# Twenty-seven TensorE products whose result nothing reads, and VectorE's late factors six tiles earlier

## The chip, the cores and the metric

The kernel runs on one core of one Trainium2 chip. The metric is the device time of one execution in microseconds (us), and a version is judged by the median of several executions. The engines are named as in the profile: PE is TensorE (PEld its weight loads), DVE is VectorE, ACT is ScalarE, POOL is GpSimd and SP issues the DMAs.

## The reference

The input `x` has 8 sequences of 1024 tokens of 512 channels, which is 64 tiles of 128 tokens. The kernel computes a layer of two residual steps:

```python
x = x + attn(layernorm(x))            # causal linear attention, 16 heads, two dense projections
x = x + ffn(layernorm(x))

def ffn(h):                           # h is 8192 x 512
    x_scale = max(abs(h).max() / 127, 1e-5)          # one number for the whole tensor
    q = clip(round(h / x_scale), -128, 127)          # int8
    return (q @ weight_int8.T) * x_scale * weight_scale.T + bias
```

What matters here is `x_scale`: it is the largest absolute value over all tiles of the second layernorm, so nothing of the second step can be quantised before the last tile of the first step is done.

## The kernel before

**Phase one** (lines 241 to 1682) walks over the 64 tiles in a software pipeline that is written out by hand for each engine. Its last work on TensorE is `project_out(N - 1)` (L728): twelve 512-column products for the last tile. VectorE then adds the residual of that tile (L1335) and, in `last_moments` (L1382 to L1403), makes its mean, variance, maximum and minimum, and with the help of ScalarE and GpSimd the largest value of each of the 128 rows, `row_max`.

**Phase two** (lines 1685 to 1949) begins with TensorE turning `row_max` from a column into rows (L1801, an f32 transpose into `acc[0]`). VectorE reduces that to one maximum (L1855), makes `x_scale` and its inverse, and the factors of the first 16 tiles (`affine`, L1863). After that every tile t goes through the same six steps:

- ScalarE scales it to int16, `scale_tile` (L1829, tile `u`);
- VectorE casts it to bf16, `quantise` (L1907, `xq`);
- TensorE transposes it in four 128x128 pieces (L1783, `tp`), and ScalarE copies that out of PSUM, `turn_out` (L1838, `xq_t`);
- TensorE multiplies, `multiply`: four 512-column products against `ffn_w` (L1793) and one that adds the bias (L1798, `fb_parts` against `one_row`);
- VectorE multiplies by the output factors, `scale_back` (L1916, `y`), and GpSimd adds the residual (L1766), after which SP stores the tile.

TensorE issues transpose(t) ahead of multiply(t - 1). VectorE issues quantise(t) ahead of scale_back(t - 2), since `BACK` is 2, so scale_back(0) stands behind quantise(2). The 64 tiles run as four rounds of 16, `RING` being 16. All engines issue strictly in the order of their code; semaphores connect them.

In the first round VectorE has some work of its own between the tiles: `split_inverse` and `fill_row` at t = 0 (which make `one_row`, read by the first bias product), `scale_columns` at t = 1, and `late_affine` (L1868 to L1873) at t = 8, which makes the factors of tiles 16 to 63. ScalarE waits for those when it begins the second round:

```python
if i == 1 and t == 0:
    act.wait_ge(affine_ready, 3)
```

PSUM in phase two is eight banks, `tp[0..3]` and `acc[0..3]`. `acc[1]`, which the change writes, is first read behind multiply(1), whose first product clears it.

Of the kernel before, what the change touches and what calls it, by code (L numbers as in the profile page):

```python
# [30 lines left out]
def build(nc, x, qkv_wt, qkv_b, qk_b, out_wt, out_b, ffn_wt, ffn_scale, ffn_bias, out):  # L31
# [62 lines left out]
    with ExitStack() as top:  # L94
        def sem(name):
            return top.enter_context(nc.semaphore(name))

        def buf(stack, name, shape, dt=F32):
            return stack.enter_context(nc.sbuf_tensor(name, shape, dt))
# [3 lines left out]
        ident_bf = buf(top, "ident_bf", [P, P], BF16)  # L103
# [11 lines left out]
        ffn_w = buf(top, "ffn_w", [P, EC, E], BF16)  # L115
# [10 lines left out]
        RING = 2 * CB  # L126
# [18 lines left out]
        ffn_w_ready = sem("ffn_w_ready")  # L145
# [1539 lines left out]
        with ExitStack() as two:  # L1685
# [4 lines left out]
            def seen(i, t):  # L1690

                return i * RING + (t + 1)
# [17 lines left out]
            acc = [two.enter_context(nc.psum_tensor(f"acc{i}", [P, E], F32)) for i in range(DEEP)]  # L1710


            def rounds(eng, body):

                for i in range(ROUNDS):
                    body(i, i == 0, i == ROUNDS - 1)
# [57 lines left out]
            @block.tensor  # L1774
            def _(pe):
                def transpose(i, t, first):

                    pe.wait_ge(xq_ready, seen(i, t))
                    if not (first and t < DEEP):

                        pe.wait_ge(xq_t_ready, seen(i, t - DEEP))
                    for k in range(EC):
                        mm = pe.transpose(tp[t % DEEP][:, k, :], xq[:, t % DEEP, k * P:(k + 1) * P], ident_bf[:, :])  # L1783
                    mm.then_inc(tp_ready, 1)

                def multiply(i, t, first):

                    pe.wait_ge(xq_t_ready, seen(i, t))
                    if not (first and t < DEEP):

                        pe.wait_ge(y_ready, seen(i, t - DEEP))
                    for k in range(EC):
                        pe.matmul(acc[t % DEEP][:, :], xq_t[:, t % DEEP, k, :], ffn_w[:, k, :], start=(k == 0), stop=False)  # L1793
                    if first and t == 0:

                        pe.wait_ge(bias_step, BIAS_STEPS)
                        pe.wait_ge(select_step, SELECT_STEPS)
                    pe.matmul(acc[t % DEEP][:, :], one_row[:, :], fb_parts[:, :], start=False, stop=True).then_inc(acc_ready, 1)  # L1798

                pe.wait_ge(row_max_ready, 1)  # L1800
                pe.transpose(acc[0][:, 0:P], row_max[:, 0:1].to_broadcast([P, P]), ident[:, :]).then_inc(rows_turned, 1)  # L1801
                pe.wait_ge(ffn_w_ready, 2)
                LAG = 1

                def body(i, first, last):
                    for t in range(RING):
                        transpose(i, t, first)
                        if not (first and t < LAG):
                            multiply(i, t - LAG, first)

                rounds(pe, body)
                for t in range(RING - LAG, RING):
                    multiply(ROUNDS - 1, t, False)
# [39 lines left out]
            def _(dve):  # L1853
# [11 lines left out]
                def late_affine():  # L1865

                    late = slice(EARLY, N)
                    dve.scalar_tensor_tensor(out=rstd_and_shift[:, 1, late], in0=all_stats[:, late, 0], scalar=-1.0,  # L1868
                                             in1=rstd_and_shift[:, 0, late], op0=ALU.mult, op1=ALU.mult).then_inc(moments_step, 1)
                    dve.tensor_scalar(affine[:, :, RING:EARLY], rstd_and_shift[:, :, RING:EARLY], inv_scale[:, 0:1], None,  # L1870
                                      ALU.mult).then_inc(affine_ready, 1)
                    dve.wait_ge(moments_step, 17)
                    dve.tensor_scalar(affine[:, :, late], rstd_and_shift[:, :, late], inv_scale[:, 0:1], None,  # L1873
                                      ALU.mult).then_inc(affine_ready, 1)
# [8 lines left out]
                def split_inverse():  # L1883
                    select(dve.tensor_copy(inv_parts[:, 0:1], inv_scale[:, :]))
                    select(dve.tensor_tensor(inv_left[:, :], inv_scale[:, :], inv_parts[:, 0:1], ALU.subtract))
                    select(dve.tensor_copy(inv_parts[:, 1:2], inv_left[:, :]))
                    select(dve.tensor_tensor(inv_left[:, :], inv_left[:, :], inv_parts[:, 1:2], ALU.subtract))

                def fill_row():

                    dve.wait_ge(part_of_ready, 1 + len(BIAS_PARTS))
                    select(dve.tensor_copy(inv_parts[:, 2:3], inv_left[:, :]))
                    select(dve.tensor_tensor(inv_own[:, :], inv_parts[:, :], part_of[:, :], ALU.mult))
                    select(dve.tensor_reduce(inv_sum[:, :], inv_own[:, :], AX.X, ALU.add))
                    select(dve.tensor_scalar(one_row[:, :], ident[:, :], 0.0, inv_sum[:, 0:1], ALU.mult, ALU.add))
                    assert m[0] == SELECT_STEPS

                def scale_columns():
                    dve.tensor_scalar(dq[:, :], w_safe[:, :], x_scale[:, 0:1], None, ALU.mult).then_inc(dq_ready, 1)

                def quantise(i, t, first):

                    dve.wait_ge(u_ready, seen(i, t))
                    if not (first and t < DEEP):

                        dve.wait_ge(tp_ready, seen(i, t - DEEP))
                    dve.tensor_copy(xq[:, t % DEEP, :], u[:, t % DEEP, :]).then_inc(xq_ready, 1)  # L1907

                def scale_back(i, t, first):


                    dve.wait_ge(acc_ready, seen(i, t))
                    if not (first and t < DEEP):

                        dve.wait_ge(res_ready, seen(i, t - DEEP))
                    dve.tensor_tensor(y[:, t % DEEP, :], acc[t % DEEP][:, :], dq[:, :], ALU.mult).then_inc(y_ready, 1)  # L1916


                BACK = 2

                def body(i, first, last):
                    for t in range(RING):
                        if first and t == 0:
                            split_inverse()
                        quantise(i, t, first)
                        if first and t == 0:
                            fill_row()
                        if first and t == 1:
                            scale_columns()
                        if first and t == RING // 2:  # L1930
                            late_affine()
                        if first and t == BACK:
                            dve.wait_ge(dq_ready, 1)
                        if not (first and t < BACK):
                            scale_back(i, t - BACK, first)

                rounds(dve, body)
                def last_tile(i, t):

# [38 lines left out]
```

## Time and profile before

| | |
|---|---|
| median of 3 runs | 1085.88 us (1086.0, 1083.85, 1085.88) |
| the profiled execution, its own time | 1084.26 us |
| its span, first to last instruction | 1082.4 us |
| mean granted TensorE clock | 0.995 |
| PE busy | 1044.3 us (96% of the span) |
| POOL, DVE, ACT busy | 867.3, 810.4, 729.8 us (80, 75, 67%) |
| chain that ended last | PE 90%, DVE 4%, POOL 2%, ACT 2% |

The time of the execution is 1.9 us longer than the span, for what lies before the first and after the last instruction. TensorE works at 0.995 of its full clock on average. The granted clock is 1.00 at full speed (2.4 GHz) and 0.50 at its lower level (1.2 GHz). In this document "start to start" means the distance between the starts of two neighbouring instructions; the duration in a row of TensorE is longer than that, since its instructions overlap in its pipeline.

### The profile page before, as it was taken

The page shows a single profiled execution, that of the slowest core. Times are in us where ns is not written, and L with a number is a line of the kernel's source. Part 1 is how long each engine was busy: PE and PEld are TensorE (multiplying, and loading weights), DVE is VectorE, ACT ScalarE, POOL GpSimd, SP SyncE. Part 2 cuts the span into 40 slices and gives each one's busy share as a digit, 9 for nine tenths or more (in the row PEclk, how much of TensorE's full clock was granted, in tenths as well). Part 3 has the DMA queues.
Part 4 walks back from the last instruction along what each step waited for, and adds up shares of the span by engine and source line. Part 5 has one row for each costly group of instructions (what it writes and reads, how often), then busy time and mean ns, then how long its engine had stood idle before and what let it go on. Part 6 is the DMA issues. An engine that isn't in the chain of part 4 may idle for free.

```text
span 1082.4 us, 29201 instructions
## 1 busy us (share of the span) xinstructions
PE 1044.3 (96%) x10695; PEld 778.0 (72%) x10708; DVE 810.4 (75%) x1603; ACT 729.8 (67%) x1320; POOL 867.3 (80%) x1094
## 2 busy tenths in 40 slices
PE   5889999999999999999999999999999999996998
PEld 3677777777777777777777877777777777763554
DVE  6677777778877877777777777877777777697776
ACT  6676666776666666666666666666667667654997
POOL 3397887888878887878788887888788878893998
PEclk9999999999999999999999999999999999998999
DMA  7223333333333333333333333333333333233995
GB/s 272 60 60 98 89 89 99 87 87 83 98 87 90 91 98 99 89 86 83 91 91 87 91 91 91 89 99 96 91 87 82 89 91 94 49 113 108 374 396 213
DMA packets 74976, 120.69 MB, mean 112 GB/s; under 512 B 16465, under 2 KB 16977, under 8 KB 74834
## 3 DMA queue, kind: packets, MB, share of 16 engines
q1 hardware_dynamic: 74304, 118.29, 37.3%
q8 instruction: 86, 1.41, 0.6%
q10 hardware_dynamic: 530, 0.54, 0.2%
q14 instruction: 56, 0.46, 0.1%
HBM read 36.97 MB, written 31.46 MB: 63 GB/s over the span
## 4 chain that ended last, share of the span: by engine, by line
PE 90%; DVE 4%; POOL 2%; ACT 2%; issue 1%; DMA 1%; ACTq 0%; SPq 0%; DVEq 0%; POOLq 0%
PE unit L647 28%; PE unit L660 14%; PE misc L728 14%; PE sc L696 5%; PE acc L1793 5%; PE o_st L784 4%; PE o_st L750 3%; PE o_st L759 3%; PE misc L714 2%; PE unit L630 2%; PE unit L680 2%; PE o_st L764 2%; PE tp L1783 1%; PE acc L1798 1%; DVE w_lo L1491 1%
## 5 line engine op out<-in xcount | busy, mean ns | idle before, releaser
L647 PE MATMUL unit<-xt_hi,w_hi 128*128 128x256 f16 x1000 | 273.2, 273 | 5.9 <-DVE w_lo L1491 2.5
L647 PE MATMUL unit<-xt_hi,w_lo 128*128 128x256 f16 x1000 | 273.2, 273 | 0.0
L647 PE MATMUL unit<-xt_lo,w_hi 128*128 128x256 f16 x1000 | 273.2, 273 | 0.0
L979 ACT ACTIVATE relu<-unit,qk_bias_scaled 128x256 f32<-128x256 f32 x250 | 117.6, 471 | 155.1 <-PE unit L647 152.0
L1317 DVE SCALAR_TENSOR_TENSOR x_ring<-sc,x_ring 128x512 f16<-128x512 f32 x256 | 174.7, 684 | 54.3 <-ACT x_ring L1021 51.3
L1021 ACT ACTIVATE x_ring<-sc 128x512 f16<-128x512 f32 x256 | 148.1, 591 | 60.3 <-PE sc L696 60.3
L476 POOL TENSOR_TENSOR qk_lo<-f_t,qk_hi 128x512 f16<-128x512 f32 x128 | 148.5, 1161 | 46.9 <-ACT qk_hi L998 46.9
L493 POOL TENSOR_SCALAR_AFFINE_SELECT x_ring<-x_ring 128x512 f16<-128x512 f16 x256 | 163.7, 640 | 22.3 <-DVE x_ring L1317 22.1
L495 POOL TENSOR_SCALAR_AFFINE_SELECT x_ring<-x_ring 128x512 f16<-128x512 f16 x256 | 167.9, 656 | 0.0
L647 PEld LDWEIGHTS unit<-xt_hi,w_hi 128*128 128x128 f16 x1000 | 97.9, 98 | 24.9 <-ACT relu L979 2.9
L647 PEld LDWEIGHTS unit<-xt_lo,w_hi 128*128 128x128 f16 x1000 | 97.9, 98 | 16.9
L647 PEld LDWEIGHTS unit<-xt_hi,w_lo 128*128 128x128 f16 x1000 | 98.0, 98 | 11.7
L506 POOL TENSOR_TENSOR s_own<-state,own_head 128x528 f32<-128x528 f32 x56 | 73.3, 1308 | 29.8 <-DVE state L1437 19.5
L660 PE MATMUL unit<-w_hi,xt_hi 128*128 128x512 f16 x256 | 97.1, 379 | 0.0
L660 PE MATMUL unit<-w_hi,xt_lo 128*128 128x512 f16 x256 | 96.9, 379 | 0.0
L660 PE MATMUL unit<-w_lo,xt_hi 128*128 128x512 f16 x256 | 96.9, 379 | 0.0
L696 PE MATMUL sc<-stack 96*128 96x128 f16 x1024 | 94.0, 219 | 1.8 <-DVE x_ring L1317 1.8
L728 PE MATMUL misc<-wo_hi,at_hi 128*128 128x512 f16 x248 | 94.0, 379 | 1.6 <-DVE at_lo L1325 1.5
L513 POOL TENSOR_TENSOR s_lo<-s_own,s_hi 128x528 f16<-128x528 f32 x56 | 72.1, 1288 | 28.9 <-ACT s_hi L1042 28.9
L728 PE MATMUL misc<-wo_hi,at_lo 128*128 128x512 f16 x248 | 94.0, 379 | 0.0
L728 PE MATMUL misc<-wo_lo,at_hi 128*128 128x512 f16 x248 | 94.0, 379 | 0.0
L997 ACT ACTIVATE f_t<-relu,eps_scaled 128x512 f32<-128x512 f32 x128 | 92.0, 719 | 0.6 <-issue 0.3
(223 smaller groups left out, 2706.6 us busy)
## 6 DMA issues: line engine op xcount, KB each, us to landing
stack<-qk_hi SPq DMA_DIRECT2D x504, 64.0 KB, 2.0
xs<-x SPq DMA_DIRECT2D x64, 256.0 KB, 2.6
stack<-qk_lo SPq DMA_DIRECT2D x256, 64.0 KB, 2.0
out<-res SPq DMA_DIRECT2D x64, 256.0 KB, 4.5
x_spill<-xs SPq DMA_DIRECT2D x56, 256.0 KB, 2.3
x_ring<-x_spill SPq DMA_DIRECT2D x56, 256.0 KB, 4.8
stack<-qkv_wt SPq DMA_DIRECT2D x6, 512.0 KB, 7.9
x_ring<-out_wt SPq DMA_DIRECT2D x1, 1024.0 KB, 12.0
```

The lines of the kernel that those rows point to most:

```text
L476: pool.tensor_tensor(qk_lo[:, g % 2, own, :], f_t[:, own, :], qk_hi[:, g % 2, own, :], ALU.subtract).then_inc(qk_lo_done, 1)
L493: pool.affine_select(out=am_hi[:, c % 2, r, :, :], in_=am_hi[:, c % 2, r, :, :], compare_op=ALU.is_ge, fill=0.0, base=0, pattern=[[0, HG], ...
L495: pool.affine_select(out=am_lo[:, c % 2, r, :, :], in_=am_lo[:, c % 2, r, :, :], compare_op=ALU.is_ge, fill=0.0, base=0, pattern=[[0, HG], ...
L506: pool.tensor_tensor(s_own[:, :, :, :], state[:, :, :, :], own_head[:, :, :, :], ALU.mult).then_inc(s_masked, 1)
L647: mm = pe.matmul(dst[:, 0:GT], wp[:, k, f:f + P], xp[:, g % 2, k, :], start=(n == 0), stop=(n == len(terms) - 1))
L660: mm = pe.matmul(dst, xp[:, g % 2, k, j * P:(j + 1) * P], wp[:, k, 2 * E:3 * E], start=(n == 0), stop=(n == len(terms) - 1))
L696: mm = pe.matmul(sc[:, r % 2, n, :], stack[0:3 * D, par, 0, h, at], stack[0:3 * D, par, 1, h, at], start=True, stop=True)
L728: mm = pe.matmul(out_bank(c), xp[:, k, :], wp[:, k, :], start=(n == 0), stop=(n == len(terms) - 1))
L979: act.activation(relu[:, i % 4, :], src[:, 0:GT], ACT.Relu, bias=qk_bias_scaled[:, f:f + 1]).then_inc(qk_done, 1)
L997: act.activation(f_t[:, own, :], relu[:, at, :], ACT.Identity, bias=eps_scaled[:, side:side + 1]).then_inc(qk_eps_done, 1)
L1021: act.activation(am_hi[:, c % 2, r, :, :], sc[:, r % 2, :, :], ACT.Copy, scale=SCORE_FACTOR).then_inc(sc_copied, 1)
L1317: dve.scalar_tensor_tensor(out=am_lo[:, c % 2, r, :, :], in0=sc[:, r % 2, :, :], scalar=SCORE_FACTOR, in1=am_hi[:, c % 2, r, :, :], op0=AL ...
```

## The change

It has two parts. On TensorE, `keep_awake(n)` issues n products of 512 columns (`ident_bf` as the weights, `ffn_w[:, 0, :]` streamed) into `acc[1]`, which nothing reads before it is cleared again; 18 of them stand ahead of the transpose of `row_max`, and 9 behind it. The wait for `ffn_w_ready` moves ahead of them. On VectorE, `late_affine` is called at t = BACK, which is 2, instead of t = RING // 2, which is 8.

```diff
+                def keep_awake(n):
+
+                    for _ in range(n):
+                        pe.matmul(acc[1][:, :], ident_bf[:, :], ffn_w[:, 0, :], start=True, stop=True)
+
+                pe.wait_ge(ffn_w_ready, 2)
+                keep_awake(18)
                 pe.wait_ge(row_max_ready, 1)
                 pe.transpose(acc[0][:, 0:P], row_max[:, 0:1].to_broadcast([P, P]), ident[:, :]).then_inc(rows_turned, 1)
-                pe.wait_ge(ffn_w_ready, 2)
+                keep_awake(9)
                 LAG = 1
...
-                        if first and t == RING // 2:
+                        if first and t == BACK:
                             late_affine()
```

On TensorE, between the last product of phase one (L728) and the first transposes of phase two (`tp<-ident_bf,xq`), the two orders stand against each other so:

```order
 L728 MATMUL unit<-wo_hi,at_lo 128x512
 L1774 UNCONDITIONAL_BRANCH
-L1801 MATMUL acc<-ident,row_max 128x128
+L1803 MATMUL acc<-ffn_w,ident_bf 128x512 x18
+L1808 MATMUL acc<-ident,row_max 128x128
+L1803 MATMUL acc<-ffn_w,ident_bf 128x512 x9
 L1783 MATMUL tp<-ident_bf,xq 128x128 x8
```

The lines with a minus stand only before, those with a plus only in the change: the transpose of `row_max` now has 18 products ahead of it and 9 behind it. (The change's own line numbers are larger than before's, by 7 from L1803 on.)

On VectorE, from the output factors `dq` of tile 1 to quantise(3), the order before is:

```order
L1899 TENSOR_SCALAR dq<-w_safe,x_scale 128x512
L1907 CAST xq<-u 128x512
L1916 TENSOR_TENSOR y<-acc,dq 128x512
L1907 CAST xq<-u 128x512
L1916 TENSOR_TENSOR y<-acc,dq 128x512
```

and in the change:

```order
L1906 TENSOR_SCALAR dq<-w_safe,x_scale 128x512
L1914 CAST xq<-u 128x512
L1875 SCALAR_TENSOR_TENSOR rstd_and_shift<-all_stats,rstd_and_shift 128x2
L1877 TENSOR_SCALAR affine<-rstd_and_shift,inv_scale 128x2x46
L1880 TENSOR_SCALAR affine<-rstd_and_shift,inv_scale 128x2x2
L1923 TENSOR_TENSOR y<-acc,dq 128x512
L1914 CAST xq<-u 128x512
```

The three instructions of `late_affine` now stand between quantise(2) and scale_back(0). Before, they stood between quantise(8) and scale_back(6):

```order
L1907 CAST xq<-u 128x512
L1868 SCALAR_TENSOR_TENSOR rstd_and_shift<-all_stats,rstd_and_shift 128x2
L1870 TENSOR_SCALAR affine<-rstd_and_shift,inv_scale 128x2x46
L1873 TENSOR_SCALAR affine<-rstd_and_shift,inv_scale 128x2x2
L1916 TENSOR_TENSOR y<-acc,dq 128x512
```

There, scale_back(6) and quantise(9) now follow quantise(8) at once. No DMA and no instruction of ScalarE, GpSimd or SP is added, removed or moved.

## Rows read from the trace of the kernel before

**Rows 1.** Stretches: start:end, length, busy time of each engine, PEclk, DMA share, GB/s

```profile
988.50:989.00 0.50, 0.33 (x1) 0.18 (x1) 0.12 (x1) 0.00 (x0) 0.00 (x0) 0.68 0.00 0
995.00:995.50 0.50, 0.50 (x6) 0.43 (x4) 0.11 (x1) 0.00 (x0) 0.00 (x0) 0.50 0.00 0
1020.00:1030.00 10.00, 9.95 (x69) 5.29 (x67) 7.48 (x16) 9.96 (x17) 9.78 (x9) 1.00 1.05 395
```

**Rows 2.** Timeline, between the phases: start, duration, engine, line, [idle before <-releaser]

```profile
984.07 0.38 PE L728 MATMUL unit<-wo_hi,at_lo 128*128 128x512 f16 x1
...
988.67 0.47 PE L1801 MATMUL acc<-ident,row_max 128*128 128x128 f32 x1 [4.22 <-DVE row_max L1403]
...
991.53 0.58 PE L1783 MATMUL tp<-ident_bf,xq 128*128 128x128 bf16 x4 [2.38 <-DVE xq L1907]
...
992.15 0.60 ACT L1838 ACTIVATE xq_t<-tp 128x512 bf16<-128x512 bf16 x1 [0.46 <-PE tp L1783]
...
992.54 0.61 PE L1783 MATMUL tp<-ident_bf,xq 128*128 128x128 bf16 x4 [0.43 <-DVE xq L1907]
...
993.37 1.49 PE L1793 MATMUL acc<-ffn_w,xq_t 128*128 128x512 bf16 x3 [0.22 <-issue]
...
993.48 0.29 DVE L1907 CAST xq<-u 128x512 bf16<-128x512 int16 x1 [0.60 <-ACT u L1829]
...
994.65 0.63 PE L1798 MATMUL acc<-fb_parts,one_row 128*128 128x512 bf16 x1
...
995.07 0.60 PE L1783 MATMUL tp<-ident_bf,xq 128*128 128x128 bf16 x4
...
995.39 0.69 DVE L1916 TENSOR_TENSOR y<-acc,dq 128x512 f32<-128x512 f32 x1 [1.61 <-PE acc L1798]
...
995.50 1.04 PE L1793 MATMUL acc<-ffn_w,xq_t 128*128 128x512 bf16 x4
```

**Rows 3.** Timeline, four f32 transposes at full clock (phase one)

```profile
979.67 0.60 PE L714 MATMUL unit<-ident,attn 128*128 128x128 f32 x4
```

**Rows 4.** Chain of waits, three of the same: start, us on the chain, what

```profile
979.94 0.34 PE unit L714 x3
```

**Rows 5.** Timeline, one tile at full clock in phase two

```profile
1000.50 0.39 PE L1783 MATMUL tp<-ident_bf,xq 128*128 128x128 bf16 x4
...
1001.80 0.39 PE L1783 MATMUL tp<-ident_bf,xq 128*128 128x128 bf16 x4
```

**Rows 6.** Timeline, around late_affine at t = 8

```profile
996.22 7.88 POOL L1766 TENSOR_TENSOR res<-y,x_ring 128x512 f32<-128x512 f32 x6 [7.99 <-DVE y L1916]
...
1002.89 1.24 DVE L1868 SCALAR_TENSOR_TENSOR rstd_and_shift<-all_stats,rstd_and_shift 128x2 f32<-128x2 f32 x1
...
1003.10 0.39 PE L1783 MATMUL tp<-ident_bf,xq 128*128 128x128 bf16 x4
...
1004.05 0.25 DVE L1870 TENSOR_SCALAR affine<-rstd_and_shift,inv_scale 128x92 f32<-128x92 f32 x1
...
1004.22 0.22 DVE L1873 TENSOR_SCALAR affine<-rstd_and_shift,inv_scale 128x4 f32<-128x4 f32 x1
...
1005.29 0.40 PE L1783 MATMUL tp<-ident_bf,xq 128*128 128x128 bf16 x4 [0.72 <-DVE xq L1907]
...
1006.66 0.40 PE L1783 MATMUL tp<-ident_bf,xq 128*128 128x128 bf16 x4
```

**Rows 7.** Timeline, an operation of L1868's kind with GpSimd idle (phase one)

```profile
983.66 0.26 DVE L1372 SCALAR_TENSOR_TENSOR rstd_and_shift<-all_stats,rstd_and_shift 128x62 f32<-128x62 f32 x1
```

**Rows 8.** Stretches with few products early in phase one, columns as in rows 1

```profile
16.00:19.20 3.20, 1.06 (x7) 0.52 (x6) 3.20 (x3) 3.20 (x5) 2.18 (x2) 1.00 1.05 391
19.30:22.60 3.30, 3.05 (x15) 2.18 (x16) 2.76 (x9) 0.20 (x1) 1.32 (x1) 0.50 0.86 317
43.00:47.00 4.00, 2.05 (x18) 1.36 (x16) 0.00 (x0) 1.28 (x4) 0.00 (x0) 1.00 0.67 162
47.00:50.00 3.00, 1.81 (x21) 1.51 (x20) 0.81 (x2) 2.65 (x6) 2.26 (x2) 1.00 0.01 3
```

## The prediction, made before the run

> **What bounds the kernel now.** I read the stretches first. In the steady part of phase two TensorE is busy 9.95 of 10 us at a clock of 1.00 [rows 1], and one tile follows the other every 1001.80 - 1000.50 = 1.30 us [rows 5]. So TensorE's own work sets the pace there, and what TensorE waits is lost for good. Phase one is just as full of products, and the change does not touch it. The places to look at are therefore where TensorE waits in phase two. There are two.
>
> The first lies between the phases [rows 2]. The last product of phase one is issued at 984.07; the transpose of `row_max` starts at 988.67 after 4.22 us of idleness, because VectorE's maximum is a chain of small steps. The clock falls at about the same moment: the slice from 988.50 has a mean of 0.68, which is full clock to about 988.68 and 0.50 after that. It is still 0.50 up to 995.50 [rows 1]. In that time TensorE does the transpose of `row_max`, the transposes of tiles 0 and 1, multiply(0) and the transpose of tile 2, and most of this is on the path: multiply(0) waits for tile 0 to come through ScalarE, and transpose(2) stands behind multiply(0) on TensorE.
>
> The second is `late_affine` at t = 8 [rows 6]. VectorE's L1868 takes 1.24 us there, quantise(9) comes late, and TensorE idles 0.72 us in front of the transpose at 1005.29.
>
> **Part one: the products.** At full clock a 512-column product takes 0.22 us start to start: four of them last 1.04 with a tail of 0.38, so (1.04 - 0.38) / 3 [rows 2]. At half clock it is (1.49 - 0.63) / 2 = 0.43 [rows 2].
>
> What they cost. The first of the 18 can be issued at 984.29, right behind the last product, and 18 x 0.22 = 3.96 end the issue at 988.25. `row_max` lets the transpose start at 988.67, so 0.42 us are spare. The nine behind it run from 988.78 to 990.76; the first transpose of `xq` starts at 991.53 before (991.38 in the sum below), so 0.6 us are spare. I price both at nothing. The cover is TensorE's wait for VectorE and ScalarE; where it is gone, each product costs 0.22 on the path. The instruction ahead of the 18 is a branch, whose own time no row shows: below, it is nothing; above, up to 0.42 is free and the rest counts in full. I take nothing, since the 4.22 us of idleness behind the branch are all put down to VectorE [rows 2]. `acc[1]` is another bank than those that VectorE reads in that time.
>
> What they give, if the clock stays at 1.00:
> - The transpose of `row_max` lasts 0.47 at half clock [rows 2]. Four f32 transposes last 0.60 at full clock [rows 3] and three of them stand on the chain with 0.34 [rows 4], so one with its tail is 0.26. Its start from idleness may add some; between 0.26 and 0.47 I take 0.32, which gives 0.15.
> - The transpose of tile 0 takes 0.58 at half clock [rows 2] and 0.39 at full [rows 5]: 0.19. ScalarE waits for its end (0.46 idle, [rows 2]), so `turn_out(0)` starts 0.34 earlier, at 991.81, and ends at 992.41.
> - multiply(0) needs that and TensorE's transpose(1), which starts at 992.54 - 0.15 = 992.39 and takes four pieces of half of (995.50 - 995.07) / 4, so 0.22. It starts at 992.61. Before, three of its four products are recorded; counted back from the bias product, 994.65 - 4 x 0.43, it began at 992.93. Gain so far 0.32.
> - multiply(0) and transpose(2) take 995.50 - 992.93 = 2.57 before, and 1.30 at full clock [rows 5]: 1.27. multiply(1) starts at 993.91 instead of 995.50, a gain of 1.59.
>
> **Part two: late_affine.** At t = 8 the transposes at 1003.10 and 1006.66 are two tiles apart. That is 3.56 us where 2.60 is the pace, so its removal gives 0.96 [rows 6]. No other wait is due behind it: ScalarE is almost as full as TensorE in the steady part, but so it is without the stall [rows 1].
>
> At its new place it stands between quantise(2) and scale_back(0), where VectorE idles 1.61 us before [rows 2]. With part one this shrinks. quantise(2) starts at 993.48 - 0.34 = 993.14 and ends at 993.43. The three operations take 0.26 + 0.17 + 0.22 = 0.65: the first by an operation of its kind and larger at a time when GpSimd had nothing to do [rows 7], the second as 1004.22 - 1004.05, the third by its duration [rows 6]. They end at 994.08. The result of multiply(0) is there 0.2 to 0.3 us behind the issue of transpose(2), which is 993.69, so 993.9 to 994.0. scale_back(0) is 0.1 to 0.2 late; with 0.69 for it and 0.29 for quantise(3), transpose(3) may start at 995.1, where TensorE would come to it at 993.91 + 1.30 - 0.22 = 994.99. I take 0.10 lost.
>
> Why 0.26 and not 1.24 for the first: at 1002.89 GpSimd was in the midst of six residual adds that end at 996.22 + 7.88 = 1004.10, and L1868 ended at 1004.13 [rows 6]; at the new place GpSimd's first add still waits for scale_back(0). The other bound, 1.24, stays for the range. The Trainium skill (SBUF — State Buffer, Who interferes with whom) says that a VectorE instruction with two inputs in SBUF contends with a GpSimd instruction that reads SBUF, and one blocks for the other's whole length. By that the first operation is short at the new place and the sum stands; by the row of 1.24 alone the sum would be smaller by 0.98.
>
> **The sum.** 1.59 - 0.10 + 0.96 = 2.45 us, 0.23%. Against the profiled execution's 1084.26 that is 1081.8. That execution lies below the median of 1085.88; the four known times (two near 1084, two near 1086) have a mean of 1085.0. I set the forecast against this mean: **1082.5**.
>
> **The rivals.**
> 1. *The clock falls again before multiply(0).* Between the nine products (end 990.8) and multiply(0) (992.61) there are only two groups of transposes. For it: early in phase one the clock fell although seven products ran in the 3.2 us before [rows 8], so a few instructions don't hold it. Against it: with 18 products in 4.0 us it held, through the stretch behind them too [rows 8], and the pause of 4.22 us ended at full clock [rows 2]. Then 0.32 of part one is left, and 0.96: 1.28 gained, 1083.0 against the profiled execution. The Trainium skill (TensorE: Matmul & The Clock Gate, Part 4: PE-mode transpose) says that a transpose does not count as activity of TensorE the way a product does, which speaks against this change; by that rule the 1.8 us would be a pause. The trace has a pause of more than twice that at full clock. Chance 0.10.
> 2. *late_affine stalls at its new place too*, with 1.24 for its first operation: 0.98 less, 1.47 gained, 1082.8. GpSimd's idleness there speaks against it. Chance 0.07.
> 3. *The products do not hold the clock at all* and it falls at about 988.7 as before. The nine then take 9 x 0.43 = 3.87 behind the transpose, to about 992.7, and transpose(0) is 1.2 late: with 0.96 from part two the time is 1084.5, no change. Nothing in the trace shows products of another kind being passed over. Chance 0.06.
> 4. *The 18 outlast VectorE's maximum: slower.* If the clock is at half when they begin, they take 18 x 0.43 = 7.7 us, to 992.0, and the transpose of `row_max` is 3.4 late; the nine end at 996.1, another 1.2 late; with 0.96 back the time is 1087.9. It decides from a mean spacing of (988.67 + 2.45 - 984.29) / 18 = 0.38 us on. Against it: the products just ahead ran at full clock, and the last has the 0.38 of it [rows 2]. Chance 0.05.
>
> **How the numbers follow.** My forecast has 0.72. This kernel's measurement tells about 0.2%, 2.2 us, from no change, and 2.45 is little more: of the 0.72 I put 0.62 beyond that bound and 0.10 within it. Rivals 1 to 3 are within it: 0.33 in all; rival 4 is the 0.05 of slower. The range runs from the lowest run less the sum and 0.5 for a rise of the clock that came later in other executions than at 995.50 (1083.85 - 2.45 - 0.5 = 1080.9) to the median less what rival 1 leaves (1085.88 - 1.28 = 1084.6).
>
> **What would show it.** Right: a granted clock of 1.00 from 984 to 1000; the 18 products ending 0.3 to 0.5 us before the transpose of `row_max`, and that lasting about 0.3; multiply(0) with 0.22 start to start; L1868's operation with under 0.3 ahead of the first scale_back; 1.30 a tile throughout tiles 3 to 60, without TensorE's 0.72 us of idleness. Wrong: the clock at 0.50 anywhere between 988 and 996 (rivals 1 and 3); a transpose of `row_max` that is preceded by no idleness of TensorE (rival 4); over 1 us for the moved operation (rival 2), or a new wait of transpose(3) for quantise(3) of more than 0.3 us.

## The result, and the profile after

The changed kernel takes 1081.84 us (median of 12 executions, 1080.29 to 1082.5); the kernel before took 1084.37 (median of 12, 1083.06 to 1086.46). The medians differ by 2.53 us, where 2.45 had been worked out. The two sets of executions as a whole give a ratio of 0.9972 (their means differ by 3.01 us), with a 95% interval of 0.9963 to 0.9981. That is a gain of 2.1 to 4.0 us, clear of the noise.

The profiled execution of the change took 1080.29 us, 3.97 less than that of before. Not all of this is the change's: the last product of phase one is issued at 982.71 where it was at 984.07, and phase one is the same code in both. So I measure from that product on, to the last bias product of the program. Before, that is 1077.87 - 984.07 = 93.80 us; now it is 1073.97 - 982.71 = 91.26. The difference, 2.54, is the change's, and it agrees with the medians. I call this distance **the tail** from here on; an execution's start does not enter it.

The timeline of the change between the phases answers to [rows 2]; its columns are the same:

```profile
982.71 0.38 PE L728 MATMUL unit<-wo_hi,at_lo 128*128 128x512 f16 x1
982.93 4.05 PE L1803 MATMUL acc<-ffn_w,ident_bf 128*128 128x512 bf16 x18
...
987.31 0.32 PE L1808 MATMUL acc<-ident,row_max 128*128 128x128 f32 x1 [0.34 <-DVE row_max L1403]
987.47 2.11 PE L1803 MATMUL acc<-ffn_w,ident_bf 128*128 128x512 bf16 x9
...
989.94 0.40 PE L1783 MATMUL tp<-ident_bf,xq 128*128 128x128 bf16 x4 [0.36 <-DVE xq L1914]
...
990.37 0.60 ACT L1845 ACTIVATE xq_t<-tp 128x512 bf16<-128x512 bf16 x1 [0.18 <-PE tp L1783]
...
991.04 0.40 PE L1783 MATMUL tp<-ident_bf,xq 128*128 128x128 bf16 x4 [0.71 <-DVE xq L1914]
991.27 1.03 PE L1793 MATMUL acc<-ffn_w,xq_t 128*128 128x512 bf16 x4
...
991.91 0.15 DVE L1875 SCALAR_TENSOR_TENSOR rstd_and_shift<-all_stats,rstd_and_shift 128x2 f32<-128x2 f32 x1
991.98 0.26 DVE L1877 TENSOR_SCALAR affine<-rstd_and_shift,inv_scale 128x92 f32<-128x92 f32 x1
...
992.16 0.22 DVE L1880 TENSOR_SCALAR affine<-rstd_and_shift,inv_scale 128x4 f32<-128x4 f32 x1
...
992.58 1.03 PE L1793 MATMUL acc<-ffn_w,xq_t 128*128 128x512 bf16 x4
992.62 0.69 DVE L1923 TENSOR_TENSOR y<-acc,dq 128x512 f32<-128x512 f32 x1 [0.24 <-PE acc L1798]
```

The 18 products fill what was idle: the transpose of `row_max` has 0.34 us of idleness before it, where it had 4.22. It lasts 0.32 instead of 0.47. The first four products of multiply(0) last 1.03 in all, which is full clock. multiply(1) begins 992.58 - 982.71 = 9.87 us behind the last product of phase one; before, 995.50 - 984.07 = 11.43 [rows 2]. That is 1.56 of the 2.54. The three moved operations end at 992.38, and VectorE still waits 0.24 us for the first product's result behind them.

The stretches of the change (columns as in [rows 1]), inside the first burst, at multiply(0) and in the steady part:

```profile
986.50:987.00 0.50, 0.47 (x3) 0.00 (x0) 0.29 (x3) 0.00 (x0) 0.29 (x2) 1.00 0.00 0
991.27:992.58 1.31, 1.31 (x14) 0.71 (x11) 0.79 (x5) 1.31 (x3) 0.00 (x0) 1.00 0.00 0
1016.00:1026.00 10.00, 10.00 (x71) 5.39 (x69) 7.53 (x16) 9.95 (x17) 9.78 (x9) 1.00 1.05 402
```

The clock is 1.00 in all three, and multiply(0) with the transposes behind it takes 1.31 us. The other 0.98 of the gain lies behind the start of multiply(1): from there to the last bias product it was 1077.87 - 995.50 = 82.37 us and is now 1073.97 - 992.58 = 81.39. These are the groups by line of TensorE from 992 to 1075 (line, names, count, busy, mean ns, then idle time before them):

```profile
L1793 PE MATMUL acc<-ffn_w,xq_t 128*128 128x512 bf16 x254 | 65.3, 379 | 0.0
...
L1783 PE MATMUL tp<-ident_bf,xq 128*128 128x128 bf16 x248 | 24.0, 219 | 0.0
```

From multiply(1) to the end of the program TensorE waits for nothing; the 0.72 us of [rows 6] are gone and nothing took their place. Between the phases 0.34 + 0.36 + 0.71 = 1.41 us of TensorE's idleness are left, all of it put down to VectorE.

### The profile page after: what moved, and what is told of

Same layout as the page of the kernel before. It is cut to its first block, busy times and chain, and to the rows that moved or that the text cites. A ratio compares the mean times of both kernels' runs of the same rounds, so it can differ in the third digit from the quotient of the medians.

```text
span 1078.5 us, 29267 instructions
## 1 busy us (share of the span) xinstructions
PE 1049.0 (97%) x10735; PEld 779.6 (72%) x10735; DVE 808.1 (75%) x1603; ACT 729.2 (68%) x1320; POOL 865.5 (80%) x1094
## 3 DMA queue, kind: packets, MB, share of 16 engines
q8 instruction: 86, 1.41, 0.6%
## 4 chain that ended last, share of the span: by engine, by line
PE 90%; DVE 4%; POOL 2%; ACT 2%; issue 1%; DMA 1%; ACTq 0%; SPq 0%; DVEq 0%; POOLq 0%
PE unit L647 29%; PE unit L660 14%; PE misc L728 14%; PE acc L1793 5%; PE sc L696 5%; PE o_st L784 4%; PE o_st L750 3%; PE o_st L759 3%; PE misc L714 2%; PE unit L630 2%; PE unit L680 2%; PE o_st L764 2%; PE tp L1783 1%; PE acc L1798 1%; DVE w_lo L1491 1%
## 5 line engine op out<-in xcount | busy, mean ns | idle before, releaser
L728 PE MATMUL misc<-wo_hi,at_hi 128*128 128x512 f16 x248 | 94.0, 379 | 1.6 <-DVE at_lo L1325 1.5
L728 PE MATMUL misc<-wo_hi,at_lo 128*128 128x512 f16 x248 | 94.0, 379 | 0.0
L728 PE MATMUL misc<-wo_lo,at_hi 128*128 128x512 f16 x248 | 94.0, 379 | 0.0
```

Of the source, the lines that this page charges most:

```text
L728: mm = pe.matmul(out_bank(c), xp[:, k, :], wp[:, k, :], start=(n == 0), stop=(n == len(terms) - 1))
```

## The experiments

All were timed against the kernel before in alternating executions on the same chip, and each has a profile. The tail is from the profile, so it has no scatter from the start of the program. The diffs are against the change.

| run | median us | ratio to before, 95% interval | tail us |
|---|---|---|---|
| before | 1084.4 to 1085.2 | 1 | 93.80 |
| the change | 1081.84 | 0.9972 (0.9963 to 0.9981) | 91.26 |
| the change again | 1082.44 | 0.9975 (0.9966 to 0.9984) | 91.26 |
| the products alone | 1083.30 | 0.9981 (0.9973 to 0.9990) | 92.23 |
| the factors alone | 1083.67 | 0.9991 (0.9982 to 1.0000) | 92.63 |
| without the nine | 1083.47 | 0.9989 (0.9980 to 0.9998) | 92.93 |
| without the eighteen | 1082.98 | 0.9980 (0.9971 to 0.9989) | 92.24 |
| transposes for products | 1081.02 | 0.9969 (0.9956 to 0.9983) | 91.25 |
| thirty for eighteen | 1083.11 | 0.9984 (0.9975 to 0.9993) | 93.29 |
| factors at t = 5 | 1082.96 | 0.9978 (0.9969 to 0.9987) | 92.25 |
| factors at t = 8, one input | 1082.35 | 0.9976 (0.9967 to 0.9985) | 92.07 |
| warm start | 1081.42 | 0.9965 (0.9951 to 0.9979) | 91.25 |
| warm ahead only | 1082.13 | 0.9966 (0.9955 to 0.9977) | 91.26 |
| warm start, filled | 1082.42 | 0.9982 (0.9973 to 0.9991) | 91.25 |

The intervals of neighbouring runs overlap; where two variants are compared with each other it is the tail that tells them apart. Each tail comes from a single execution, and a median holds the scatter of phase one too, so the two need not agree: the gain in medians is up to 1.3 us larger than that in tails (transposes for products, thirty for eighteen).

### The two parts, each alone

The products alone:

```diff
-                        if first and t == BACK:
+                        if first and t == RING // 2:
                             late_affine()
```

> The 27 products alone; late_affine back at t = 8. My theory is that the change has two gains that add up: the clock (1.57 us up to the transpose of tile 3) and the factors (0.96). Then this takes 1084.4 - 1.6 = 1082.8, with the clock at 1.00 throughout the join, 9.9 us from the last product of phase one to multiply(1), and a first operation of late_affine of over 1 us with 0.7 us of idleness of TensorE behind it. Rival: the clock gives nothing here, since the path runs through VectorE and ScalarE; then it is 1084.4, no change.

The timeline of the products alone, at t = 8:

```profile
1001.57 1.24 DVE L1875 SCALAR_TENSOR_TENSOR rstd_and_shift<-all_stats,rstd_and_shift 128x2 f32<-128x2 f32 x1
...
1003.98 0.40 PE L1783 MATMUL tp<-ident_bf,xq 128*128 128x128 bf16 x4 [0.73 <-DVE xq L1914]
```

The tail is 92.23, which is 93.80 - 1.57 and 91.26 + 0.97: both terms of the sum, measured apart. The median, 1083.30, is 1.57 below the 1084.87 of before on that chip. The 1.24 us and the idleness of 0.73 are back as they were.

The factors alone:

```diff
-                keep_awake(18)
...
-                keep_awake(9)
```

> late_affine at t = 2 alone; no product that nothing reads. My theory: 1084.4 - 0.96 = 1083.4; the clock falls in the join as before, 11.4 us from the last product of phase one to multiply(1), the moved operations take 0.5 to 0.7 us together, and TensorE keeps 1.30 us a tile from tile 3 on. Rival (the idleness at t = 8 was made good later, by ScalarE or the DMAs): 1084.4, no change, with some other wait of about 1 us later in phase two.

Its timeline between the phases:

```profile
989.44 0.45 PE L1807 MATMUL acc<-ident,row_max 128*128 128x128 f32 x1 [4.32 <-DVE row_max L1403]
...
995.39 0.52 PE L1798 MATMUL acc<-fb_parts,one_row 128*128 128x512 bf16 x1
995.75 0.39 PE L1783 MATMUL tp<-ident_bf,xq 128*128 128x128 bf16 x4
```

The tail is 92.63, so 1.17 shorter than before, where 0.96 was expected. The rest is the clock's: it fell and came back about 0.5 us sooner, counted from the last product of phase one. It was back while the bias product of tile 0 ran (0.52, between 0.63 at half clock [rows 2] and 0.38 at full), and multiply(1) begins 11.23 us behind that last product instead of 11.43. So what the clock costs without the products depends on where its rise falls. The moved operations took 0.15, 0.27 and 0.22, in a wait that still had 1.19 us left.

### Each burst alone

Without the nine:

```diff
-                keep_awake(9)
```

> The change without the 9 products behind the transpose of row_max. TensorE then has 3.8 us from that transpose to multiply(0) with only two groups of transposes in them. Theory one (such a pause is enough to lose the clock in this place): multiply(0) runs at 0.43 us a product in the profile, and the time is 0.8 to 1.3 above the change's 1081.8, so 1082.6 to 1083.1. Theory two (the transposes are enough, the nine are not needed): 1081.8, with the clock at 1.00 throughout.

```profile
989.31 0.32 PE L1808 MATMUL acc<-ident,row_max 128*128 128x128 f32 x1 [0.34 <-DVE row_max L1403]
991.93 0.40 PE L1783 MATMUL tp<-ident_bf,xq 128*128 128x128 bf16 x4 [2.29 <-DVE xq L1913]
...
993.27 1.35 PE L1793 MATMUL acc<-ffn_w,xq_t 128*128 128x512 bf16 x4
...
995.26 1.91 PE L1793 MATMUL acc<-ffn_w,xq_t 128*128 128x512 bf16 x4
```

That is its timeline; this is the stretch in which the clock was down (columns as in [rows 1]):

```profile
993.83:997.24 3.41, 3.41 (x13) 1.46 (x11) 1.43 (x6) 2.31 (x4) 1.26 (x1) 0.50 0.00 0
```

The transposes still run at full clock (0.40), multiply(0) begins at full clock and loses it on the way (1.35 for four products, where full clock takes 1.03), and all of multiply(1) runs at half (1.91). The tail is 92.93, which is 1.67 above the change. Theory one holds as to the kind: the pause does lose the clock. Its price, 0.8 to 1.3, was too low, because I had taken the fall to cost multiply(0) alone. Here TensorE was busy for all of the 3.41 us in which the clock was at 0.50, on its own path. At full clock the same work takes half of that, so 1.7 us are lost, as the tail shows.

Without the eighteen:

```diff
-                keep_awake(18)
```

> The change without the 18 products ahead of the transpose of row_max. The clock should fall before that transpose, as before. Theory one: the nine begin at half clock, take up to 3.9 us and make the first transpose of xq up to 1.2 us late, but bring the clock back before multiply(0) is through; the time lies between 1082.6 and 1083.6, more than 0.7 above the change. Theory two (the clock comes back at once as soon as there are products): 1081.8 to 1082.1.

```profile
988.80 0.29 PE L1807 MATMUL acc<-ident,row_max 128*128 128x128 f32 x1 [4.32 <-DVE row_max L1403]
989.26 3.46 PE L1803 MATMUL acc<-ffn_w,ident_bf 128*128 128x512 bf16 x8 [0.17 <-issue]
992.56 0.61 PE L1783 MATMUL tp<-ident_bf,xq 128*128 128x128 bf16 x8
993.63 1.04 PE L1793 MATMUL acc<-ffn_w,xq_t 128*128 128x512 bf16 x4 [0.47 <-ACT xq_t L1844]
```

Here the nine (one record is missing) run at half clock, since the clock fell during the transpose ahead of them. They push the first transposes of `xq` from 7.23 to 8.46 us behind the last product of phase one, 1.23 late. But the clock comes back with them: the transposes and multiply(0) are at full clock. The tail is 92.24, 0.98 above the change. Theory one holds, with 1082.98 in its range.

### What holds the clock, and what the burst may cost

Transposes for products:

```diff
-                        pe.matmul(acc[1][:, :], ident_bf[:, :], ffn_w[:, 0, :], start=True, stop=True)
+                        for k in range(EC):
+                            pe.transpose(acc[1][:, :].bitcast(BF16)[:, k * P:(k + 1) * P], ffn_w[:, 0, k * P:(k + 1) * P], ident_bf[:, :])
```

> The change with each of the 27 products replaced by four bf16 transposes of the same 512 columns, into the same bank; nothing reads them either. Theory one (a transpose does not count as activity the way a product does, as the Trainium skill has it): the clock falls within the join although TensorE is busy, and the time is 1.2 to 1.7 above the change, about 1083.0 to 1083.5. Theory two (any streamed column counts here): the change's time, 1081.8, and a clock of 1.00 throughout, 9.9 us from the last product of phase one to multiply(1).

```profile
982.94 4.18 PE L1804 MATMUL acc<-ident_bf,ffn_w 128*128 128x128 bf16 x72
987.32 0.32 PE L1809 MATMUL acc<-ident,row_max 128*128 128x128 f32 x1 [0.20 <-DVE row_max L1403]
987.48 2.17 PE L1804 MATMUL acc<-ident_bf,ffn_w 128*128 128x128 bf16 x36
989.94 0.40 PE L1783 MATMUL tp<-ident_bf,xq 128*128 128x128 bf16 x4 [0.28 <-DVE xq L1915]
991.04 0.40 PE L1783 MATMUL tp<-ident_bf,xq 128*128 128x128 bf16 x4 [0.71 <-DVE xq L1915]
```

The clock is 1.00 throughout and the tail is 91.25, the change's own. From 982.94 to 991.04, for 8.1 us, TensorE began nothing but transposes. Theory one falls: 108 transposes held the clock as well as the 27 products did. Whether transposes alone would also bring it back from half, this run does not show.

Thirty for eighteen:

```diff
-                keep_awake(18)
+                keep_awake(30)
```

> The change with 30 products instead of 18 ahead of the transpose of row_max. My theory: the change's 18 cost nothing only because 0.34 us are left before that transpose. Twelve more are 12 x 0.217 = 2.6 us, so the transpose comes 2.6 - 0.34 = 2.26 late, without idleness in front of it, and the time is 1081.8 + 2.3 = 1084.1, no better than before. Rival: the transpose is not held up by what stands ahead of it, or the delay is made good; then 1081.8.

```profile
982.68 6.42 PE L1803 MATMUL acc<-ffn_w,ident_bf 128*128 128x512 bf16 x29
988.94 0.27 PE L1808 MATMUL acc<-ident,row_max 128*128 128x128 f32 x1
```

(One record of the 30 is missing.) The transpose of `row_max` has no idleness in front of it any more and starts 988.94 - 982.25 = 6.69 us behind the last product of phase one, 2.09 later than in the change. The tail is 93.29, 2.03 above the change: nearly all of the lateness reaches the end. The median, 1083.11, is 1.0 lower than expected and 1.76 below before, so "no better than before" was wrong for the timed executions, and the loss against the change is less sure there than in the profile. The expected 2.26 was a little too much because the room is larger than the 0.34 us of idleness, which begin only where the last product ends. Counted from issue, as in the prediction, the 18 take 18 x 0.216 = 3.89 us (4.05 with a tail of 0.38, so 0.216 each) and end at 986.82, which leaves 0.49; 12 x 0.216 - 0.49 = 2.10. The 18 are free only by that.

### Why the factors cost 1 us at t = 8

Factors at t = 5:

```diff
-                        if first and t == BACK:
+                        if first and t == 5:
                             late_affine()
```

> The change with late_affine at t = 5, where GpSimd's residual adds have begun. Theory one: the first operation has two inputs in SBUF and waits for GpSimd's running add, wherever it stands in the steady part; it takes between 0.5 and 1.3 us here, TensorE idles for most of what is over the 0.35 us that VectorE has to spare in a tile, and the time is 0.3 to 1.0 above the change, 1082.1 to 1082.8. Theory two: t = 8 was special (a coincidence with a DMA or a bank); then the operation takes about 0.15 and the time is the change's 1081.8.

```profile
998.39 1.23 DVE L1875 SCALAR_TENSOR_TENSOR rstd_and_shift<-all_stats,rstd_and_shift 128x2 f32<-128x2 f32 x1
```

GpSimd's residual adds of that time are these:

```profile
995.76 3.84 POOL L1766 TENSOR_TENSOR res<-y,x_ring 128x512 f32<-128x512 f32 x3 [6.57 <-DVE y L1923]
```

The operation ends at 999.62, GpSimd's third add at 999.60. The same coincidence stands in [rows 6]. The tail is 92.25, 0.99 above the change and at the upper end of what theory one allowed (the median, 1082.96, is 0.16 beyond it): t = 8 was not special.

At t = 8 with one tensor input:

```diff
-                    dve.scalar_tensor_tensor(out=rstd_and_shift[:, 1, late], in0=all_stats[:, late, 0], scalar=-1.0,
-                                             in1=rstd_and_shift[:, 0, late], op0=ALU.mult, op1=ALU.mult).then_inc(moments_step, 1)
+                    for c in range(EARLY, N):
+                        dve.tensor_scalar(rstd_and_shift[:, 1, c:c + 1], all_stats[:, c:c + 1, 0], -1.0, rstd_and_shift[:, 0, c:c + 1],
+                                          ALU.mult, ALU.mult).then_inc(moments_step, 1)
...
-                        if first and t == BACK:
+                        if first and t == RING // 2:
```

> The change with late_affine back at t = 8, but its first operation as two operations of one column each with a single tensor input (the other factor as a per-row scalar). Theory one: the 1.24 us are a wait for GpSimd's add that two tensor inputs in SBUF bring; with one input each takes under 0.3 us, VectorE's late work is some 0.5 to 0.7 us in all, and the time is within 0.4 of the change, 1081.8 to 1082.2, where the two-input form at t = 8 was 1.0 above it. Theory two: any operation at that place waits; then one of the two takes about 1 us and the time is 1082.8.

```profile
998.03 3.88 POOL L1766 TENSOR_TENSOR res<-y,x_ring 128x512 f32<-128x512 f32 x3
...
1000.68 0.32 DVE L1876 TENSOR_SCALAR rstd_and_shift<-all_stats,rstd_and_shift 128x1 f32<-128x1 f32 x2
1000.93 1.04 DVE L1878 TENSOR_SCALAR affine<-rstd_and_shift,inv_scale 128x92 f32<-128x92 f32 x1
```

Both theories were too simple. The two one-input operations take 0.32 together while GpSimd adds, as theory one has it, but the wait is not gone: the next operation, which has one tensor input too but 92 columns, takes 1.04 instead of 0.26. It ends at 1001.97, and GpSimd's add at 1001.91. The tail is 92.07, 0.81 above the change. So it is not the number of inputs alone that lets an operation pass beside GpSimd. What cured it in these runs is a place where GpSimd has nothing to do.

### A warm start

Profiles showed TensorE's products at half clock somewhere between 17 and 25 us of the program too, so I tried the same means there, on top of the change. First the change again, on that chip:

> The change itself, unaltered, on the chip of the two runs beside it. 2.4 to 2.6 us below the runs of before of this chip; with before near 1084.6 that is 1082.1.

It came to 0.9975, with the tail at 91.26. Then the warm start:

```diff
+                def warm(n):
+                    for _ in range(n):
+                        pe.matmul(misc[:, :], ones_bf[:, :], ones_bf[:, 0:1].to_broadcast([P, 512]), start=True, stop=True)
+                warm(15)
                 sum_squares(1)
...
                         if g == 0 and i % HG == 0 and n % (3 * HALF) == 0:
+                            if i == 0:
+                                warm(4)
```

> The change, and the same means at the start of the program: 15 products of ones that nothing reads ahead of the first sums of squares, and 4 in front of each of the two waits of the first projection for w_lo. Profiles so far show the start at half clock, or a fall of the clock at 19.3 to 20.3 us, at another place in each execution. Theory one: this costs 0.6 to 1.6 us, and much of the scatter between executions; with the clock held the time is 0.5 to 1.5 below the change on this chip, about 1081.0, and its runs lie closer together. Theory two (the start waits for the weights' DMAs, not for TensorE): no change against the change's own time, or slower by up to 1 us where the products stand in the way.

Without the two `warm(4)`:

> As the run before it, without the 4 products in front of each of the two waits for w_lo. If the fall at 19.3 to 20.3 us is what costs, this stays near the change's own time with a fall still in the profile; if the cold first products cost, it is as fast as the run with all of them.

And with `warm(7)` and `warm(4)` there, and another `warm(4)` behind `sum_squares(1)`:

> The warm start with its pauses filled: 15 products ahead, 4 behind the first sums of squares, 7 and 4 in front of the two waits for w_lo. In the warm start's profile the clock had fallen again by 14.4 us, after a stretch with few products, and the second half of the first projection began at 20.12, 0.6 behind where it stood without the products in front of it (19.48). Theory one: with the clock held through 20 us that half begins at about 19.5 at full clock, and the time is 0.4 to 1.0 below the warm start's, about 4.0 to 4.8 below before. Theory two: the products stand in the way of the transposes and projections, and nothing is gained, or up to 1 us lost, against the warm start's 3.7.

The first two gave 0.9965 and 0.9966, not to be told from the change's 0.9975. The warm start's median lies 1.02 below the change's on that chip, as theory one has it, but it comes from five executions, and their spread is 2.1 us, as the change's is. Which of its two parts would matter stays open. The third run speaks against theory one. Its median is 2.65 below before, where 4.0 to 4.8 was expected with the clock held. Its timeline shows the second half of the first projection at full clock and at 19.37, as theory one wanted:

```profile
19.37 0.28 PE L649 MATMUL unit<-xt_hi,w_hi 128*128 128x256 f16 x1
```

and yet the last product of phase one is issued at 984.85, 2.14 later than in the profile of the change, where that projection ran at half clock until 19.64. Two waits make up nearly all of the 2.14, and TensorE runs at full clock in this stretch. 1.04 is `w_lo`, which VectorE makes in 3.51 us instead of 2.47 (see the last section). The other 1.0 is a pause of TensorE between two products of a projection, from 44.90 to 47.60: 2.70 us, where the other 13 profiles have 1.72 to 1.75. What it waits for there was not followed. That the added products stand in the way, as theory two says, is not shown either. None of these versions is shown to beat the change.

## Why the prediction was right

- **The 18 are free.** Predicted: 0.42 us spare between the end of their issue and the transpose of `row_max`; measured 0.49. With thirty the cover was gone and the transpose came 2.09 later, the end 2.03, as 0.22 a product less the spare time has it. The nine end their issue at 987.47 + 9 x 0.216 = 989.41, so 0.53 were spare there, where 0.6 was expected.
- **The clock's 1.59 us.** The transpose of `row_max` at 0.32, transpose(0) at 0.40 and multiply(1) at 9.87 us behind the last product (9.84 was worked out) came as priced. The products alone gained 1.57.
- **late_affine's 0.96 us.** The change stands 0.97 below the products alone.
- **Its cost at the new place** was the one term that was mis-sized: 0.65 us for the three operations, and 0.10 lost. The operations took 0.47 from the first's start to the last's end, the first 0.15 instead of 0.26, and VectorE had 0.24 to spare behind them. Nothing was lost, which with the other terms makes 2.54 instead of 2.45.
- **The forecast's base.** I set the sum against a mean of 1085.0; the medians of before in the sessions were 1084.37, 1084.87, 1085.15 and 1085.07. 1082.5 was 0.7 above the measured 1081.84, and 0.6 of that is the base.
- **The rivals.** The clock did not fall ahead of multiply(0). Without the nine it falls 0.56 us into multiply(0), so the rival was nearly right about the place; its price of 1.17 would have been too small (1.67 measured). The rule of the Trainium skill that stood beside it (TensorE: Matmul & The Clock Gate, Part 4: PE-mode transpose), that a transpose does not count as activity the way a product does, is not borne out here: transposes alone held the clock at 1.00 for 8.1 us. The measurement decides. Rival 3 had the nine at half clock to their end and everything behind them too; without the eighteen the nine did run at half, and transpose(0) was 1.23 late, but the clock was back right behind them.
- **Why the operation waits at t = 8.** The reason given, GpSimd's running add, held at t = 5 as well. What the Trainium skill says (SBUF — State Buffer, Who interferes with whom) agrees: two tensor inputs contend with a GpSimd instruction that reads SBUF, and so can a `tensor_scalar` with one, when it runs in a two-port mode; the trace shows 1.24 for the first and 1.04 for the second, beside 0.15 and 0.26 with GpSimd idle. That the 92-column operation was in such a mode is not shown by any row.

## What to carry to other kernels

Where TensorE waits several microseconds for a serial chain and the work behind the wait is on the path, look at the granted clock in the first products behind it, and price them at both levels. Here work that nothing reads held the clock at 1.00 where it stood in both the wait of 4.22 us and the sparse stretch behind it; with either left out, part of the work behind ran at 0.50. It was free only while it ended before what TensorE waits for, so count the spare time in units of one product. A small VectorE operation in the steady part took 1.24 us beside GpSimd's adds of 1.28, and 0.15 with GpSimd idle; look for a place where GpSimd is idle, and measure variants from a fixed point behind the start, not from the program's first instruction.

## What had not been expected

**A part of the scatter between executions is a race at 17 us.** In the 14 profiles the last product of phase one is issued anywhere from 982.25 to 985.02, although from the first residual of phase one on (at 87.38 to 90.08) the pace is the same within 0.5 us. So the scatter comes from the first 90 us. At 16 us VectorE makes two halves of `w_lo` (two tensor inputs in SBUF), and at 17 GpSimd begins to add a bias. In the change's profile:

```profile
15.71 2.47 DVE L1491 SCALAR_TENSOR_TENSOR w_lo<-stack,w_scale,w_hi 128x1024 f16<-128x1024 f32 x2
...
17.16 3.36 POOL L454 TENSOR_TENSOR xs<-xs,o_bias 128x512 f32<-128x512 f32 x2 [3.78 <-DMA o_bias<-out_b]
```

and in that of the filled warm start:

```profile
15.80 3.51 DVE L1500 SCALAR_TENSOR_TENSOR w_lo<-stack,w_scale,w_hi 128x1024 f16<-128x1024 f32 x2
16.96 3.48 POOL L454 TENSOR_TENSOR xs<-xs,o_bias 128x512 f32<-128x512 f32 x2 [3.35 <-DMA o_bias<-out_b]
```

Where VectorE's second half begins first, the two take 2.47; where GpSimd does, 3.49 to 3.51. In the five profiles with 2.47 that product is issued at 982.25 to 983.46, in the nine with 3.5 at 984.07 to 985.02. The clock is a rival for this, since in eight of the nine late profiles the products of the first projection are at half clock until 22.5 us or later, and in the five early ones until 20.9 at most. The distance from the end of `w_lo` to the first residual tells the two apart. It is 69.64 to 69.73 us in eight profiles, four with either order, although their products are at half clock until 23.42 in one of them and never in two. So the 1.0 us that the order costs `w_lo` reaches the end of phase one, and half clock until then costs nothing that can be seen.

In the other six profiles the distance is 69.93 to 70.66. Two of them are the warm starts with products in front of the second half (70.07, and 70.66 with the pause at 45 us told above). In the other four, half clock lasts to between 23.93 and 25.13 us, so a return that late goes with 0.2 to 0.8 us more. The rest of the scatter is in when `w_lo` is begun, 15.24 to 16.35; where that comes from stays open. All of this is read from the profiles: a kernel that fixes the order, with GpSimd's add held back behind `w_lo`, was not tried.

**The granted clock of a stretch reads 1.00 before its first record.** In the change's trace the first record of the clock begins at 19.80 us. The column shows 1.00 from 17 to 18 us, while the products there take 0.42 us, as long as those at 19.55 to 22.5 us of the kernel before, where the column shows 0.50 [rows 8]. Early in a program the durations are the better witness.
